# State-space stage: where the third mixture's first weights are split, the head or the scan loop

## The reference, cut to the stages that the change touches

Four layers, each an attention-like block and a feed-forward block with a layer norm after each. The third layer's pair is a state-space scan (512 tokens, 256 inner channels, 16 states) and a mixture of one shared and eight routed experts.

## Time and profile before

| | before |
|---|---|
| median of the runs | 470.65 us |
| profiled execution, its own time | 471.5 us |
| its span on the slowest core (core 4) | 469.7 us |
| spans of all cores | 464.3 to 469.7 us |
| busy: PE, DVE, ACT, POOL | 90%, 82%, 50%, 43% |
| L2059 scan, DVE, x32 | mean 1212 ns |
| L2049 input product, DVE, x32 | mean 660 ns |
| L1887 product with C, POOL, x31 | mean 1271 ns |
| first and last scan start | 291.8 and 344.3 us |

### The profile page before, as it was taken

How to read it: one execution, slowest core, us unless ns; L and a number is a source line. 1 busy time by engine, 2 the same in 40 slices (tenths; PEclk the granted TensorE clock), 3 DMA queues, 4 the chain that set the end, 5 groups by cost and what they waited for, 6 DMA issues and landing times.

```text
span 469.7 us, 6898 instructions; the slowest of 8 cores (464.3 to 469.7 us)
## 1 busy us (share of the span) xinstructions
PE 421.2 (90%) x2358; PEld 319.7 (68%) x2358; DVE 384.6 (82%) x761; ACT 233.9 (50%) x411; POOL 202.8 (43%) x188
## 2 busy tenths in 40 slices
PE   8998999879999998989999985988878999987993
PEld 6876667758889897968888742322246788875773
DVE  5987398777988866389999789999977999869895
ACT  3350685134345433478887276555516777523120
POOL 2875035244444441523664340777742466422101
PEclk9998899998999999999999996799999999999798
DMA  6850300050000000027230060000002230000000
GB/s 160 241 149 2 89 1 1 4 191 1 0 1 1 3 1 17 29 91 179 91 103 0 1 181 0 1 0 0 1 0 91 90 114 5 0 1 1 2 1 22
DMA packets 11131, 21.97 MB, mean 47 GB/s; under 512 B 3060, under 2 KB 5784, under 8 KB 11032
## 3 DMA queue, kind: packets, MB, share of 16 engines
q1 hardware_dynamic: 10440, 18.76, 13.3%
q0 software_dynamic: 512, 2.62, 2.1%
q10 hardware_dynamic: 144, 0.15, 0.1%
HBM read 21.26 MB, written 0.26 MB: 46 GB/s over the span
## 4 chain that ended last, share of the span: by engine, by line
PE 57%; DVE 24%; ACT 8%; issue 5%; DMA 3%; POOL 2%; POOLq 1%; SPq 1%; DVEq 0%; ACTq 0%
DVE m_h L2059 6%; PE bank L1617 6%; PE bank L62 5%; PE bank L66 5%; PE bank L63 5%; ACT bank L1926 4%; PE bank L346 4%; PE bank L1024 4%; PE bank L1025 4%; PE bank L1028 4%; PE bank L607 3%; PE bank L1576 2%; DMA f_rank<-in_f_rank 2%; PE bank L1602 2%; PE bank L1650 2%
## 5 line engine op out<-in xcount | busy, mean ns | idle before, releaser
L1249 DVE TENSOR_TENSOR f_hl<-bank,f_hh 128x512 fp32r<-128x512 f32 x92 | 63.0, 688 | 3.6 <-ACT f_hh L983 1.2
L926 POOL TENSOR_TENSOR f_w_l<-f_w_in,f_w_h 128x1024 fp32r<-128x1024 f32 (+1 forms) x19 | 41.2, 2166 | 47.5 <-ACT f_w_h L949 47.5
L346 PE MATMUL bank<-still 128*128 128x256 bf16 x394 | 53.8, 293 | 1.1 <-POOL still L386 1.1
L1887 POOL TENSOR_TENSOR m_hc<-m_h,m_cs 128x512 f32<-128x512 f32 x31 | 39.4, 1271 | 23.8 <-DVE m_h L2059 23.8
L1240 DVE CAST f_hh<-bank 128x512 fp32r<-128x512 f32 x66 | 45.4, 689 | 3.6 <-ACT bank L972 2.0
L346 PEld LDWEIGHTS bank<-still 128*128 128x128 bf16 x394 | 40.8, 105 | 11.0 <-issue 2.5
L1981 PE MATMUL bank<-m_hc,idF 128*128 128x512 f32 x64 | 37.0, 670 | 9.9 <-POOL m_hc L1887 9.9
L1454 POOL TENSOR_TENSOR a_up_in<-a_up_in 128x256 f32<-128x256 f32 x32 | 24.0, 762 | 48.5 <-DVE a_up_in L1723 48.3
L936 POOL TENSOR_TENSOR f_acc<-f_acc,f_tmp 128x512 f32<-128x512 f32 x20 | 25.9, 1294 | 41.5 <-DVE f_tmp L1211 41.5
L62 PE MATMUL bank<-f_hh,f_w_h 128*128 128x512 f32 x92 | 38.0, 413 | 4.7 <-DVE f_hl L1249 4.6
L2059 DVE TENSOR_TENSOR_SCAN m_h<-bank,m_dbu 128x512 f32<-128x512 f32 x32 | 38.7, 1212 | 0.0
(11 more groups left out here) (377 smaller groups left out, 1096.1 us busy)
## 6 DMA issues: line engine op xcount, KB each, us to landing
f_w_in<-in_f_w SPq DMA_DIRECT2D x19, 512.0 KB, 5.2
a_up_in<-in_a_up SPq DMA_DIRECT2D x5, 512.0 KB, 7.1
f_w_in<-in_f_w SPq DMA_DIRECT2D x8, 256.0 KB, 4.7
f_sel<-in_f_sel POOLq DMA_DIRECT2D x3, 512.0 KB, 9.0
m_sel<-in_m_sel POOLq DMA_DIRECT2D x1, 1024.0 KB, 11.0
a_fw_in<-in_f_w SPq DMA_DIRECT2D x1, 576.0 KB, 5.2
a_cs<-in_a_cs SPq DMA_DIRECT2D x2, 256.0 KB, 7.7
a_wout<-in_a_wout SPq DMA_DIRECT2D x1, 512.0 KB, 12.0
```

Source lines behind the costliest of these rows:

```text
L346: self.nc.tensor.matmul(bank[:, 0:T], self.still[:, 0:P], self.still[:], start=True, stop=True)
L926: pool.tensor_tensor(w_l[:, e % WR, :], w_in[:, e % RAW, :], w_h[:, e % WR, :].bitcast(F32), ALU.subtract).then_inc(w_low, 1)
L1249: v.tensor_tensor(hl[:, k % HR, :], hidden, hh[:, k % HR, :].bitcast(F32), ALU.subtract).then_inc(h_split, 1)
```

```diff
--- before.py
+++ after.py
@@ -4,6 +4,7 @@
 
 
 from collections import namedtuple
+from functools import partial
 from contextlib import ExitStack
 
 import concourse.bass as bass
@@ -259,8 +260,8 @@
             self.run(f1(), *m2_setups, over="a1")
             f1_room.close()
             f2_room = room("f2", "right")
-            f2_setup, f2 = self.mixture(f2_room, "logits", ACT.Silu, 1, 4, high_by="vector")
-            self.run(m2(), f2_setup, over="f1")
+            f2_setups, f2 = self.mixture(f2_room, "logits", ACT.Silu, 1, 4, in_steps=True)
+            self.run(m2(), *f2_setups, over="f1")
             m2_room.close()
             f3_room, a3_room = room("f3", "left"), room("a3", "left")
             f3_turns, f3 = self.fp4_mlp(f3_room)
@@ -761,7 +762,7 @@
         return setup, main
 
     def mixture(self, sb, router, act_fn, n_shared, ht, rms=False, biases=False, latent=False,
-                high_by="scalar"):
+                in_steps=False):
 
 
 
@@ -824,22 +825,32 @@
                 act.activation(b2h[:], b2[:], ACT.Copy)
             act.activation(wrh[:], wr_in[:], ACT.Copy).then_inc(wr_high, 1)
 
-        def setup_vector(dve):
-            for e in range(EARLY):
-                dve.wait_ge(first_loaded[e], 16)
-                nc.vector.tensor_copy(w_h[:, e, :], w_in[:, e, :]).then_inc(first_high, 1)
-            dve.wait_ge(wr_loaded, 16 * len(loads))
-            nc.vector.tensor_copy(wrh[:], wr_in[:]).then_inc(wr_high, 1)
-
-        def setup_gpsimd(pool):
+        def expert_scalar(e, act):
+            act.wait_ge(first_loaded[e], 16)
+            act.activation(w_h[:, e, :], w_in[:, e, :], ACT.Copy).then_inc(first_high, 1)
+
+        def router_scalar(act):
+            act.wait_ge(wr_loaded, 16 * len(loads))
+            act.activation(wrh[:], wr_in[:], ACT.Copy).then_inc(wr_high, 1)
+
+        def start_gpsimd(pool):
             pool.dma_start(sel[:], I[f"{tag}_sel"]).then_inc(sel_loaded, 16)
-            for e in range(EARLY):
-                pool.wait_ge(first_high, e + 1)
-                pool.tensor_tensor(w_l[:, e, :], w_in[:, e, :], w_h[:, e, :].bitcast(F32), ALU.subtract)
             pool.memset(G[:], 0.0).then_inc(g_set, 1)
             if n_shared:
                 pool.wait_ge(g_set, 1)
                 pool.memset(G[:, :, 0, 0:n_shared], 1.0)
+
+        def expert_gpsimd(e, pool):
+            pool.wait_ge(first_high, e + 1)
+            pool.tensor_tensor(w_l[:, e, :], w_in[:, e, :], w_h[:, e, :].bitcast(F32), ALU.subtract)
+
+        def setup_gpsimd(pool):
+            start_gpsimd(pool)
+            for e in range(EARLY):
+                expert_gpsimd(e, pool)
+            router_gpsimd(pool)
+
+        def router_gpsimd(pool):
             pool.wait_ge(wr_high, 1)
             pool.tensor_tensor(wrl[:], wr_in[:], wrh[:].bitcast(F32), ALU.subtract)
             if biases:
@@ -847,8 +858,11 @@
             pool.wait_ge(sel_loaded, 16)
 
 
-        setup = Engines(setup_sync, setup_gpsimd, *((idle, idle, setup_vector) if high_by == "vector" else
-                                                    (setup_scalar, idle, idle)))
+        setup = Engines(setup_sync, setup_gpsimd, setup_scalar, idle, idle)
+        if in_steps:
+            setup = (Engines(setup_sync, start_gpsimd, idle, idle, idle),
+                     *(Engines(idle, partial(expert_gpsimd, e), partial(expert_scalar, e), idle, idle) for e in range(EARLY)),
+                     Engines(idle, router_gpsimd, router_scalar, idle, idle))
 
         def main():
             V, ta, te, tb_, s1, s2 = (sb(n, [P, NTILE, NR]) for n in ("V", "ta", "te", "tb", "s1", "s2"))
@@ -1856,6 +1870,11 @@
             given = self.hand_over("m2", tail)
             entered = self.entered
 
+            def next_part(q, at):
+
+                n = (q - at) // 8 + 1
+                return slice(n, n + 1) if q >= at and (q - at) % 8 == 0 and n <= 3 else slice(0)
+
             def after_first(t):
 
                 return t.rearrange("p (s t) -> p s t", s=S)[:, :, 1:]
@@ -1877,7 +1896,7 @@
                 ahead(sp)
 
             def gpsimd(pool, ahead):
-                ahead(pool)
+                ahead(pool, slice(1))
                 for q in range(NQ - 1):
                     n = q // NCH
                     pool.wait_ge(h_done, q + 1)
@@ -1885,6 +1904,7 @@
                     if q >= RC:
                         pool.wait_ge(sum_done, q - RC + 1)
                     pool.tensor_tensor(hc[:, q % RC, :], h[:, q % RH, :], cs[:, n % 2, :], ALU.mult).then_inc(hc_done, 1)
+                    ahead(pool, next_part(q, 10))
                 for s in range(S):
                     tail[s].pool(pool)
 
@@ -1904,7 +1924,6 @@
                 act.activation(dbl[DT, :], ps[bDBL][DT, :], ACT.Copy).then_inc(dt_kept, 1)
                 act.activation(bc[0:32, :], ps[bDBL][0:32, :], ACT.Copy)
                 act.activation(bc_hi[32:64, :], ps[bDBL][32:64, :], ACT.Copy).then_inc(bc_kept, 1)
-                ahead(act)
 
                 for k in range(NCH):
                     act.wait_ge(dp_ps, k + 1)
@@ -1930,6 +1949,7 @@
                         if n >= 2:
                             act.wait_ge(hc_done, 2 * n - 2)
                         act.activation(cs[:, n % 2, :], ps[bC[n % 2]][:], ACT.Copy).then_inc(c_kept, 1)
+                    ahead(act, next_part(q, 7))
                 for s in range(S):
                     tail[s].act(act)
 
```

## The result

The changed kernel took 473.99 us (median of 6 runs, 472.68 to 474.37) where the kernel before took 470.86 us beside it (median of 6). The ratio is 1.0064, 95% interval 1.0051 to 1.0077. The profiled execution has a span of 472.2 us on its slowest core, core 4 again (before: 469.7 us).

What follows compares the result with a forecast made beforehand. The prediction took VectorE to bound both the stage's head and the scan loop. A head gain of 1.65 us and no loop cost gave 470.65 - 1.65 = 469.00 us, range 467.9 to 470.5 us.

Steps and rivals of the forecast that it cites:

- The head gains 1.65 us: Head of the state-space stage: without the router's rounding, VectorE's low half starts at 280.67 instead of 282.32 us, gaining 1.65 us.
- ScalarE has room for the roundings in the loop: Scan loop: ScalarE idles 1.02 us before every second decay, a rounding takes 1.05 us, and the decay can be late.
- GpSimd falls 1.9 us behind and catches up: Scan loop: a 2.34 us split against 0.45 us idle per step leaves GpSimd 1.89 us behind, recovered in four to five steps.
- the copy of C: Scan loop: it waits for GpSimd's product three steps back; may slip somewhat under a microsecond, taken up by the early decay.
- So the loop should cost nothing: Scan loop, bound by VectorE at 1.72 us a step: the added ScalarE and GpSimd work was to cost 0 us.
- the state ring: Scan loop: the ring of four states holds VectorE off for about 4 us more than GpSimd needs now.
- The case named for the other side: Scan loop: GpSimd's lag reaches the scan, twice 1.89 us lost against 1.65 us gained, 472.8 us; chance of slower 0.07.

## Why the prediction was wrong

The forecast was 469.0 us, a small gain; measured were 473.99 us, 0.64% more than the kernel before.

**Main cause.** GpSimd's whole split of 2.35 us in the scan loop leaves TensorE idle, for 2.41 us the first time and 2.06 us the second. With each gap the granted TensorE clock falls from 1.00 (2.4 GHz) to 0.50 (1.2 GHz), on the slowest core for some 6 and 10 us, and at that clock TensorE, not VectorE, sets the pace: two steps take 4.86 us (broadcasts of B at 334.46 and 339.32 us) instead of 3.43 us (at 305.24 and 308.67 us, before the first gap). The loop lost 4.7 us: its first and last scan were 57.2 us apart, after 52.5 us in the kernel before. With TensorE's gap filled by 18 matmuls on constant data, and GpSimd's lag left as it was, the clock stayed at 1.00, the scans were 52.5 to 53.2 us apart again on all cores, and the ratio to the kernel before, measured beside it, was 0.9973 where the change alone had 1.0064.

**The head gains 1.65 us: right for the core that was read.** It was taken from the time that VectorE stood in the router's rounding ahead of the low half of B and C. Measured on core 4: 22.4 us from the stage's first matmul to the first scan before, 20.7 us after. It was a gain of 1.6 to 1.7 us only on four of the cores, the slowest among them. On the other four the head took 21.1 us before and gained 0.4 us: there the router's rounding ended before ScalarE did and held nothing up. What they gained was in a small VectorE instruction behind the low half (128x32), which took 0.62 us beside GpSimd's presets of the gates before and 0.18 us after.

**ScalarE has room for the roundings in the loop: right.** With them in place and GpSimd's splits cut into 128-column pieces, the kernel ran at 0.9977 of the kernel before, and VectorE waited for no decay.

**GpSimd falls 1.9 us behind and catches up: right, as long as TensorE keeps its clock.** With TensorE's gap filled by matmuls on constant data, GpSimd caught up in five products and the same lag cost VectorE no time. In the changed kernel the copy of C waited 0.83 us and the next decays took that up, as forecast, but after four products GpSimd in its turn had to wait for the sums of a slow TensorE.

**"So the loop should cost nothing": the step that failed.** The lag was followed to VectorE, through the state ring and through the copy of C, but not to TensorE, which sums GpSimd's products one by one and has to stop when they stop. TensorE does not occur in the prediction of the loop: its part was put at nothing without a reason, and the runs showed 4.7 us there. It has room at the full clock: 1.12 us of work for each pair of matmuls in a step of 1.71 us, and the broadcasts. It has none at half clock. The trace of before showed it: from 295 to 300 us the clock was 0.56 and TensorE was busy for 5.00 of 5.00 us, with the four matmuls of two steps at 3.78 us instead of 1.98 us; VectorE was busy for all of that stretch, so nothing was lost there yet.

```profile
294.50 3.78 PE L1981 MATMUL bank<-m_hc,idF 128*128 128x512 f32 x4 [1.79 <-POOL m_hc L1887]
```

The page "TensorE: Matmul & The Clock Gate" of the Trainium skill (Part 1, What's actually happening) puts it as "the default state is throttled, and activity releases the throttle"; these traces agree, with 0.50 after a gap of 2.41 us and 1.00 where the gap was filled.

**The case named for the other side** was 472.8 us, by the lag reaching the scan through the copy of C or the ring of states. The time came out near it, 473.99 us, by luck and not by that way: VectorE never waited for the ring, the decays took up the late copy of C, and all that VectorE waited for in the loop was broadcasts of B from TensorE, 4.1 us. The other side was given a chance of 0.07, too little for work added to the engine that feeds TensorE.

**How much a gap costs** depends on how long the clock stays low. With the first expert's split in pieces and only the second one whole, all cores had a gap of 2.39 to 2.41 us; the scans were 55.4 to 55.7 us apart on the three cores that were at half clock for about 10 us, and 53.1 to 53.7 us apart on the four that were for about 3.4 us. What decides that length, and how short a gap does no harm, was not tried.

## What to carry to other kernels

Where an engine feeds TensorE, it is not enough that added work fits into its idle time on average; each piece should fit. Here two pieces of 2.35 us cost 4.7 us of the loop, and the same work in pieces of 0.45 us, each in the 0.44 us that GpSimd idles per step, cost nothing. Follow a new lag to every engine that waits for the lagging one, and ask of TensorE in particular what it needs at half clock. Where the work can't be cut, fillers on TensorE during the gap may do as well, as they did here (0.9973 of the kernel before, against 0.9977 with the pieces).

## What the runs showed of the hardware that was not expected

VectorE's rounding to a reduced float took very different times in the head of the kernel before. Timeline of core 4:

```profile
275.70 0.68 DVE L830 CAST f_w_h<-f_w_in 128x1024 fp32r<-128x1024 f32 x1
...
276.96 2.41 DVE L830 CAST f_w_h<-f_w_in 128x1024 fp32r<-128x1024 f32 x1 [0.57 <-DMA f_w_in<-in_f_w]
...
279.45 2.35 POOL L838 TENSOR_TENSOR f_w_l<-f_w_in,f_w_h 128x1024 fp32r<-128x1024 f32 x1 [0.63 <-DVE f_w_h L830]
...
281.73 0.53 POOL L839 MEMSET f_G<- 128x512 f32 x1
```

The same 1024 columns took 0.68 us with GpSimd idle and 2.41 us when GpSimd's split (276.48 to 278.82 us) had begun first; that rounding ended 0.55 us after the split. The 8 columns of the router took 2.00 us and ended at 282.29 us, behind GpSimd's second split (until 281.80 us) and its memset (until 282.26 us). On four other cores the second large rounding followed right behind the first and began before the split, and the two took 1.28 to 1.29 us together. So it seems that what stood on the path in the head was mostly GpSimd's work, and that the gain of 1.6 us came from taking VectorE out of its way; this is read from the rows, and no run tested it alone. The page "SBUF — State Buffer" of the Trainium skill (Who interferes with whom) says that a copy or cast of VectorE in a two-port mode and a GpSimd instruction exclude each other, the later one waiting for the whole of the other. This trace agrees, with the 2.41 and 0.68 us above. The scan loop's products on VectorE and GpSimd, which run side by side at 0.66 and 1.27 us, show no such wait.
